# A two-layer graph kernel on one core: edge attributes loaded in pieces of four groups, fills issued more often, DVE's later loops moved by 40 instructions

## The chip, the cores and the metric

The kernel runs on one core of a Trainium2 chip. The metric is device time in microseconds of one execution; a kernel's time is the median of its runs. A profiled execution gives the trace, in which times are counted from the first instruction of the span.

## The reference, cut to what matters

There are 50,000 nodes of 128 features and 25,000 edges, sorted by their target `dst`; many edges share a target, and the targets crowd at the low node numbers.

```python
# layer 1: mean of the attributes of a node's incoming edges, two matmuls, residual, norm
sums = segment_sum(edge_attr, dst); counts = segment_sum(ones, dst)
agg  = sums / max(counts, 1)
y    = relu(concat([x, agg]) @ W1 + b1) @ W2 + b2          # 256 -> 256 -> 128
x1   = layernorm(x + y)
# layer 2: attention over incoming edges, 8 heads of 16, residual, norm
q, k, v = split(x1 @ qkv_w.T + qkv_b)
scores  = (q[dst] * k[src]) summed per head * 0.25
w       = softmax of scores over the edges of one dst
out     = layernorm(x1 + segment_sum(v[src] * w, dst) @ out_w.T + out_b)
```

## The kernel before

All work goes in groups of 512: 98 groups of nodes (NG) and 49 groups of edges (EG). Each engine has its own instruction stream, and the order of all work is written out by hand: `steps` unrolls the first groups, puts the middle into a hardware loop of eight groups per pass, and unrolls the rest. Semaphores order the engines; `stand` only adds one to a gate semaphore. The trace shows four stages.

The opening sums the attributes of edges (`attr_load`, `sums`, `mask`, `mean_act`). SP loads the attributes of one edge group, transposed to 128 features by 512 edges (256 KB), into one of four slots of `attr_sb`; the load of group g waits until the scan of group g-4 is done (`a_scan`). PE writes a mask of 0 and 1 into a PSUM bank (`mask`, L910), DVE runs a scan over mask and attributes that restarts where the target changes (L661), PE transposes the sums back (L941), ACT divides by the counts (L500), and POOL scatters the rows to `table_scratch` in HBM, 128 rows per indirect DMA (L383). That table has to be zero before: ACT issues 25 zero fills, 24 of them of 1 MB (L484, L487), four at the start, one after every fourth edge group (`ZPACE`), and the rest after the last group. SP also loads the x rows of the first four node groups in this stage.

The node stage runs over 98 node groups. SP loads x rows (L276) and the summed rows (`mean_load`, L332) into four slots of `xn` and `an`; the x load of group g waits until group g-4 has been transposed by PE and added to the result by DVE (`n_T`, `n_z`). PE transposes both (L960), ACT and DVE split each into a high and a low part (L518, L519, L733, L740), and PE multiplies (L974, L985); DVE and ACT add and normalize twice, and SP stores x1 to the table and a first form of the output. POOL, beside it, finishes its scatters and gathers the x1 rows of the edges' targets (L390).

The edge stage runs over 49 edge groups. POOL gathers the x1 rows of the edges' sources (L390, four indirect DMAs a group) and scatters the finished rows of the output ten groups later (L383, four a group). PE, ACT and DVE compute the attention with three scans a group on DVE (L807, L885, L890). The order of instructions on POOL is gathers of group g, then scatters of group g-10, without a break.

DVE has three hardware loops: over eight groups of sums, of nodes (`node_dve`) and of edges (`edge_dve`).

Of the kernel before, what the change touches and what calls it, by code (L numbers as in the profile page):

```python
# [12 lines left out]
P = 128  # L13
NODES = 50000
EDGES = 25000
TILES = 4
GROUP = TILES * P
NG = -(-NODES // GROUP)
EG = -(-EDGES // GROUP)
EPAD = EG * GROUP  # L20
# [12 lines left out]
ZNUM = -(-NODES // ZSTEP)  # L33
ZREGIONS = (0, 2, 10, ZNUM)
ZFIRST = 4
ZPACE = 4
ZTAIL = 16
SINGLE = (EG - 1) // 4 * 4 - 4
UNROLL = 8
NORM1_DVE = 1  # L40
LATE = 1
MASK_BANKS = (0, 1, 4, 5)
RCOUNT_MADE = 8
TILES_MADE = 11
# [4 lines left out]
def build(nc, x, attrT, dst_tile, next_tile, src_tile, dst_row, prev_row, first_dst, last_dst, w1, b1, w2, b2, qkv_wT, qkv_b, out_wT,  # L49
# [7 lines left out]
    with ctx:  # L57
        def sb(name, shape, dt=F32):
            return ctx.enter_context(nc.sbuf_tensor(name, shape, dt))

        def sem(name):
            return ctx.enter_context(nc.semaphore(name))
# [39 lines left out]
        attr_sb = sb("attr_sb", [P, 4, GROUP])  # L102
        sumT = sb("sumT", [P, 4, GROUP])
# [5 lines left out]

        xn = sb("xn", [P, 4, TILES, P])  # L110
        an = sb("an", [P, 4, TILES, P])
        xT = sb("xT", [P, 2, GROUP])
        aT = sb("aT", [P, 2, GROUP])
        hT = sb("hT", [P, 2, 2, GROUP])
# [55 lines left out]
        banks = [ctx.enter_context(nc.psum_tensor(f"bank{i}", [P, GROUP], F32)) for i in range(8)]  # L170
# [6 lines left out]
            e_back e_rden e_attn e_attnT e_attnTs e_o e_z e_stats e_aggr e_sd e_rs e_nb e_out e_carry scattered stored needs_in""".split()  # L177
        s = {n: sem(n) for n in names}
        attr_in = [sem(f"attr_in{k}") for k in range(4)]
        zero_out = [sem(f"zero_out{k}") for k in range(len(ZREGIONS) - 1)]  # L180
        dst_in = [sem(f"dst_in{k}") for k in range(4)]
        mean_out = [sem(f"mean_out{k}") for k in range(4)]
# [10 lines left out]
        def steps(eng, total, lag, body, begin=0):  # L193


            first = max(-(-(4 + lag) // UNROLL), begin // UNROLL) * UNROLL
            last = (total - 1) // UNROLL * UNROLL
            for g in range(begin, first):
                body(g, g % 4, g // 4)
            with eng.Fori(first // UNROLL, last // UNROLL) as i:  # L200
                for n in range(UNROLL):
                    body(i * UNROLL + n, n % 4, i * (UNROLL // 4) + n // 4)
            for g in range(last, total + lag):
                body(g, g % 4, g // 4)
# [5 lines left out]
        def wait(eng, semaphore, value):  # L210

            if not isinstance(value, int) or value > 0:
                eng.wait_ge(semaphore, value)

        def slot_count(g, k, per, back=0):

            if isinstance(g, int):
                return ((g - k) // 4 + 1 - back) * per
            return (g - k) * (per // 4) + (1 - back) * per
# [4 lines left out]
        def node_rows(t, g):  # L224
            return t[bass.ds(node_base(g), GROUP), :].rearrange("(p j) f -> p j f", j=TILES)
# [9 lines left out]
        def stand(eng, gate):  # L235

            eng.sem_inc(s[gate], 1)
# [9 lines left out]
        def _(sp):  # L247
# [1 line left out]
                sp.dma_start(t, src).then_inc(s["rows_in"], 16)  # L249
            sp.dma_start(ident[:, :], ident_c).then_inc(s["ident_in"], 16)  # L250

            def attr_load(g, k):
                wait(sp, s["a_scan"], g - 3)
                stand(sp, "gate_sp")
                sp.dma_start(attr_sb[:, k, :], attrT[bass.ds(g, 1), :, :].rearrange("g p e -> (g p) e"))\
                    .then_inc(attr_in[k], 16)

            for g in range(4):
                attr_load(g, g)
            sp.wait_ge(s["setup_c"], 5)  # L260
            sp.dma_start(bias_d.rearrange("(a k) f -> a k f", a=1),
                         bias_part[:, :, :, :].rearrange("a k b f -> a (k b) f")).then_inc(s["bias_out"], 16)
# [9 lines left out]
            def x_load(g, k):  # L272
                wait(sp, s["n_T"], g - 3)
                wait(sp, s["n_z"], g - 3)
                stand(sp, "gate_sp")
                sp.dma_start(xn[:, k, :, :], node_rows(x, g)).then_inc(node_in[k], 16)  # L276

            def edge_load(g, k, _=None):
                if not isinstance(g, int) or 4 <= g < EG:
                    attr_load(g, k)  # L280
                if isinstance(g, int) and 20 <= g < 24:
                    x_load(g - 20, k)

            for g in range(4, 8):
                edge_load(g, g % 4)
            sp.wait_ge(s["setup_v"], RESET_MADE)
            sp.dma_start(reset_d.rearrange("(p c) -> p c", p=ER), reset_bf).then_inc(s["masks_out"], 16)
            sp.wait_ge(s["bias_out"], 16)
            sp.dma_start(bias3[:, :, :], bias_d.rearrange("(k b) f -> k b f", b=2)).then_inc(s["bias_in"], 16)
            for g in range(8, 24):  # L290
                edge_load(g, g % 4)
            steps(sp, EG, 0, edge_load, begin=24)
            sp.wait_ge(s["masks_out"], 16)


# [22 lines left out]
            def mean_load(g, k):  # L318
                need = sp.value_load(need_scattered[:, bass.ds(g, 1)], min_val=1, max_val=EG)
                wait(sp, s["n_T"], g - 3)  # L320
                stand(sp, "gate_sp")
                sp.wait_ge(s["scattered"], need)
                stand(sp, "gate_sp")
                if isinstance(g, int):
                    for r in range(len(zero_out)):
                        if last_fill(node_base(g) + GROUP) > ZREGIONS[r]:
                            sp.wait_ge(zero_out[r], region_zeroed(r))
                else:
                    for r in range(len(zero_out)):
                        sp.wait_ge(zero_out[r], region_zeroed(r))  # L330
                stand(sp, "gate_sp")
                sp.dma_start(an[:, k, :, :], node_rows(table_d, g)).then_inc(node_in[k], 16)  # L332

            for q in range(4):
                mean_load(q, q)

# [35 lines left out]
        def _(pool):  # L372
# [15 lines left out]
            def gather(source, index, target, done):  # L388
                for j in range(TILES):
                    pool.indirect_dma_start(  # L390
                        out=target(j), out_offset=None, in_=source,
                        in_offset=bass.IndirectOffsetOnAxis(ap=index[:, j:j + 1], axis=0),
                        bounds_check=NODES - 1, oob_is_err=False,
                    ).then_inc(done, 16)
# [37 lines left out]
            def gather_dst(g):  # L432

                pool.wait_ge(s["stored"], pool.value_load(need_stored[:, g:g + 1], min_val=1, max_val=NG))
                wait(pool, dst_in[g % 4], slot_count(g, g % 4, 64, 1))
                stand(pool, "gate")
                gather(table_d, gather_i[:, g * TILES:(g + 1) * TILES], lambda j: rows[:, g, j, :], dst_in[g % 4])

            for g in range(EG - LATE):
                gather_dst(g)  # L440
# [6 lines left out]
            def layer1_rows(g, k, _=None):  # L447
                if inside(g, EG):
# [3 lines left out]
                    gather(table_d, src_idx[:, k, :], lambda j: xs[:, k, j, :], gathered[k])  # L452
                if isinstance(g, int) and g < LATE:
                    gather_dst(EG - LATE + g)
                h, m = g - 10, (k - 10) % 4
# [15 lines left out]
        def _(act):  # L471
# [23 lines left out]
            def mean_act(g, k, q):  # L495
                h, m = g - 1, (k - 1) % 4
                if inside(h, EG):
                    act.wait_ge(s["a_back"], h + 1)
                    for j in range(TILES):
                        i = nc.scalar.activation(rows[:, bass.ds(h, 1), j, :].rearrange("p g f -> p (g f)"),  # L500
                                                 banks[2 + m % 2][:, j * P:(j + 1) * P], ACT.Copy,
                                                 scale=rcount_t[:, bass.ds(h * TILES + j, 1)])
                    i.then_inc(s["a_mean"], 1)

            filled = ZFIRST
            for g in range(1, EG + 1):
                mean_act(g, g % 4, g // 4)
                if g % ZPACE == 0 and filled < ZNUM:
                    zero_fill(filled)
# [129 lines left out]
        def _(dve):  # L639
            V = nc.vector  # L640
# [11 lines left out]
            V.memset(start_row[:, :], 0.0)  # L652
            V.memset(eps[:, :], EPS).then_inc(s["consts_set"], 1)

            def sums(g, k, _=None):
                dve.wait_ge(s["a_same"], g + 1)
                dve.wait_ge(attr_in[k], slot_count(g, k, 16))
                wait(dve, s["a_back"], g - 3)
                wait(dve, s["a_scan"], g)
                start = 0.0 if isinstance(g, int) and g == 0 else sumT[:, (k - 1) % 4, GROUP - 1:GROUP]  # L660
                V.tensor_tensor_scan(sumT[:, k, :], banks[MASK_BANKS[k]][:, :], attr_sb[:, k, :], start,  # L661
                                     ALU.mult, ALU.add).then_inc(s["a_scan"], 1)

            dve.wait_ge(s["rows_in"], 32)
# [42 lines left out]
            dve.wait_ge(s["setup_t"], 5)  # L707
            V.tensor_scalar(needs_i[:, :], banks[6][0:1, 0:4 * P], 1.0, None, ALU.max).then_inc(s["needs_made"], 1)

            steps(dve, EG, 0, sums, begin=4)  # L710

            dve.wait_ge(s["weights_in"], 16 * 8)
            V.tensor_copy(w1_hi[:, :, :], w1_sb).then_inc(s["w1_split"], 1)
# [5 lines left out]
            def node_dve(g, k, _=None):  # L719
# [61 lines left out]
                if inside(t, NG):  # L781
                    dve.wait_ge(s["n_rs2"], t + 1)
                    V.scalar_tensor_tensor(nb2[:, kt, :], mv2[:, kt, :, 0], -1.0, rs2[:, kt, :], ALU.mult, ALU.mult)\
                        .then_inc(s["n_nb2"], 1)

            steps(dve, NG, 6, node_dve)

            for r in range(len(zero_out)):
# [115 lines left out]
        def _(pe):  # L904
            T = nc.tensor

            def mask(g, k):
                wait(pe, s["a_scan"], g - 3)
                for half in range(2):
                    i = T.matmul(banks[MASK_BANKS[k]][:, half * EROW:(half + 1) * EROW],  # L910
                                 pick_bf[0:ER, bass.ds(g * 2 + half, 1)].to_broadcast((ER, P)), same_bf,
# [173 lines left out]
```

## Time and profile before

| | |
|---|---|
| time, 3 runs | 1306.04 us median (1300.88 to 1309.93) |
| profiled execution | 1305.95 us, span 1304.1 us |
| PE, DVE, ACT, POOL busy | 81%, 81%, 70%, 63% of the span |
| mean granted TensorE clock | 0.92 |
| DMA over the span | 149 GB/s; above 300 GB/s in the first four of 40 slices |

The time of a run and the span of the trace differ by what lies before the first and behind the last instruction, 1.9 us in the profiled execution. The clock is granted in steps of 1.2 and 2.4 GHz, and 1.00 is the higher one.

### The profile page before, as it was taken

To read this page: it belongs to the slowest core of one execution; us is meant where nothing else is said; L and a number is where in the kernel's file an instruction comes from. 1 tells how busy PE (TensorE), PEld (TensorE's weight loads), DVE (VectorE), ACT (ScalarE), POOL (GpSimd) and SP (SyncE) were. 2 spreads that over 40 slices of the span, in tenths; PEclk is the share of its full clock that TensorE was granted. 3 is DMA by queue.
4 is the path that set the end of the run, shared out by engine and by line. 5 is a ranking of instruction groups with operands and counts; after the bars stand their busy time and mean duration, and the time that the engine had idled before them with its cause. 6 is when DMAs were issued, how large, how long until landed. Compare 5 with 4: busy or idle time off the path is not lost. (4 is left out here: it accounts for less than half of the span.)

```text
span 1304.1 us, 25654 instructions
## 1 busy us (share of the span) xinstructions
PE 1062.2 (81%) x5742; PEld 777.4 (60%) x5742; DVE 1053.8 (81%) x3543; ACT 913.9 (70%) x2104; POOL 826.3 (63%) x797
## 2 busy tenths in 40 slices
PE   4675899999999999999996478888677777777762
PEld 3444678888888888888885244555444444444441
DVE  6672588898898989898989198999878888888872
ACT  3663588989898989898988356666565665655582
POOL 2777777777777732112122754777777777777776
PEclk8776899999999999999999698998998998989975
DMA  8999576677777766565654311111121112121111
GB/s 304 334 344 377 144 228 218 214 222 222 234 223 232 221 212 195 185 194 191 187 192 156 87 46 34 45 46 47 50 54 50 53 52 57 50 55 55 54 41 35
DMA packets 116651, 193.67 MB, mean 149 GB/s; under 512 B 35708, under 2 KB 45506, under 8 KB 113508
## 3 DMA queue, kind: packets, MB, share of 16 engines
q1 hardware_dynamic: 86568, 123.38, 30.3%
q0 software_dynamic: 25088, 43.70, 11.6%
q10 hardware_dynamic: 4924, 25.92, 5.4%
q14 instruction: 59, 0.48, 0.1%
q8 instruction: 12, 0.20, 0.1%
HBM read 97.72 MB, written 102.72 MB: 154 GB/s over the span
## 5 line engine op out<-in xcount | busy, mean ns | idle before, releaser
L390 POOL DMA_INDIRECT rows<-table_scratch,gather_i x196 | 197.2, 1006 | 244.3 <-SPq L358 186.3
L383 POOL DMA_INDIRECT out<-an,out_idx x196 | 221.1, 1128 | 65.3 <-issue 62.2
L390 POOL DMA_INDIRECT attr_sb<-table_scratch,src_idx x196 | 209.9, 1071 | 77.7 <-issue 74.0
L383 POOL DMA_INDIRECT table_scratch<-rows,scatter_i x196 | 194.6, 993 | 75.3 <-issue 55.8
L985 PE MATMUL bank<-w_sb,hT 128*128 128x128 f32 x1568 | 201.1, 281 | 0.0
L985 PEld LDWEIGHTS bank<-w_sb,hT 128*128 128x128 f32 x1568 | 182.4, 191 | 22.2 <-issue 22.2
L534 ACT ACTIVATE o<-o,nb,rs 128x128 f32<-128x128 f32 x392 | 160.8, 487 | 0.0
L585 ACT ACTIVATE xT<-bank 128x512 f32<-128x512 f32 x49 | 29.3, 597 | 165.5 <-PE bank L1007 165.5
L549 ACT ACTIVATE hT<-bank,b_sb 128x512 f32<-128x512 f32 x196 | 122.3, 676 | 5.8 <-PE bank L974 5.8
L541 ACT ACTIVATE x<-x,nb,rs 128x128 f32<-128x128 f32 x294 | 123.1, 487 | 2.6 <-DVE nb L736 2.6
L518 ACT ACTIVATE x_hi<-bank 128x512 fp32r<-128x512 f32 x98 | 58.6, 598 | 85.1 <-PE bank L960 74.9
L1004 PE MATMUL bank<-ident,attr_sb 128*128 128x128 f32 x196 | 34.1, 301 | 81.7 <-DMA attr_sb<-table_scratch,src_idx 81.7
L1004 PEld LDWEIGHTS bank<-ident,attr_sb 128*128 128x128 f32 x196 | 23.6, 149 | 117.6 <-DMA attr_sb<-table_scratch,src_idx 89.5
L974 PE MATMUL bank<-x_hi,w_hi 128*128 128x512 f32 x196 | 85.6, 437 | 0.0
L751 DVE BATCH_NORM_STATS2 st<-x 128x6 f32<-128x128 f32 x392 | 84.6, 278 | 0.0
L733 DVE TENSOR_TENSOR x_lo<-bank,x_hi 128x512 fp32r<-128x512 f32 x98 | 67.6, 690 | 19.5 <-ACT x_hi L518 19.4
L770 DVE BATCH_NORM_STATS2 st<-o 128x6 f32<-128x128 f32 x392 | 82.1, 271 | 0.3
L661 DVE TENSOR_TENSOR_SCAN sumT<-bank,sumT,attr_sb 128x512 f32<-128x512 f32 x48 | 61.6, 1283 | 24.1 <-DMA attr_sb<-attrT 14.6
L577 ACT ACTIVATE an<-xn,nb,rs 128x128 f32<-128x128 f32 x196 | 80.2, 489 | 0.4 <-DVE nb L835 0.4
L856 DVE TENSOR_TENSOR xn<-bank,rows 128x512 f32<-128x512 f32 x49 | 33.9, 691 | 55.3 <-PE bank L1034 54.9
L974 PE MATMUL bank<-a_hi,w_hi 128*128 128x512 f32 x196 | 77.5, 396 | 0.0
L974 PE MATMUL bank<-x_hi,w_lo 128*128 128x512 f32 x196 | 77.2, 394 | 0.0
(139 smaller groups left out, 2798.2 us busy)
## 6 DMA issues: line engine op xcount, KB each, us to landing
xn<-x SPq DMA_DIRECT2D x98, 256.0 KB
an<-table_scratch SPq DMA_DIRECT2D x98, 256.0 KB
table_scratch<-x SPq DMA_DIRECT2D x98, 256.0 KB
out<-o SPq DMA_DIRECT2D x98, 256.0 KB
table_scratch<-mx ACTq DMA_DIRECT2D x24, 1024.0 KB, 7.4
attr_sb<-attrT SPq DMA_DIRECT2D x49, 256.0 KB, 4.7
reset_sb<-reset_scratch SPq DMA_DIRECT2D x49, 128.0 KB
table_scratch<-rows,scatter_i POOLq DMA_INDIRECT x196
```

What stands on the lines that cost most here:

```text
L383: pool.indirect_dma_start(out=target, out_offset=bass.IndirectOffsetOnAxis(ap=index[:, j:j + 1], axis=0), in_=source(j), in_offset=None, b ...
L390: pool.indirect_dma_start(out=target(j), out_offset=None, in_=source, in_offset=bass.IndirectOffsetOnAxis(ap=index[:, j:j + 1], axis=0), b ...
L534: i = nc.scalar.activation(o2[:, m, j, :], o2[:, m, j, :], ACT.Identity, bias=nb2[:, m, j:j + 1], scale=rs2[:, m, j:j + 1])
L541: i = nc.scalar.activation(x1[:, m, j, :], x1[:, m, j, :], ACT.Identity, bias=nb1[:, m, j:j + 1], scale=rs1[:, m, j:j + 1])
L549: i = nc.scalar.activation(hT[:, m % 2, c, :], banks[2 + 2 * (m % 2) + c][:, :], ACT.Relu, bias=b1_sb[:, c:c + 1])
L577: i = nc.scalar.activation(o3[:, m, j, :], z3[:, m, j, :], ACT.Identity, bias=nb3[:, m, j:j + 1], scale=rs3[:, m, j:j + 1])
L661: V.tensor_tensor_scan(sumT[:, k, :], banks[MASK_BANKS[k]][:, :], attr_sb[:, k, :], start, ALU.mult, ALU.add).then_inc(s["a_scan"], 1)
L733: V.tensor_tensor(x_lo[:, k % 2, :], banks[0][:, :], x_hi[:, k % 2, :], ALU.subtract)
L751: i = V.bn_stats(st1[:, kz % 2, j, :], x1[:, kz, j, :])
L770: i = V.bn_stats(st2[:, kr % 2, j, :], o2[:, kr, j, :])
L974: i = T.matmul(bank[:, :], left, right[:, m % 2, :], start=(n == 0), stop=(n == 5))
L985: i = T.matmul(bank[:, j * P:(j + 1) * P], hT[:, m % 2, c, j * P:(j + 1) * P], w2_sb[:, c, :], start=False, stop=(c == 1 and j == TILES - 1))
```

## The change

Attributes of four edge groups now come in one load of 128 rows of 8 KB (`chunk_load`), into one of two buffers in turn: `attr_sb`, and the tensor `an`, which the node stage uses later. The host lays the attributes out for that. Pieces 0 to 12 hold groups 0 to 48; piece 0 is still loaded as four parts, and piece 1 right behind it with no wait; piece c from 2 on waits until the scans of piece c-2 are done. The x loads of the first four node groups follow pieces 8 to 11. As `an` is an attribute buffer, the first `mean_load` waits for the scan of the 48th group. `ZPACE` goes from 4 to 3: one zero fill after every third edge group. DVE's sums are still a loop of eight groups per pass, with its waits written by piece. Forty increments of a gate semaphore (`PAGE_PAD`) stand ahead of DVE's node loop, so that its node loop and edge loop lie 40 instructions later in its stream.

```diff
-ZPACE = 4
+ZPACE = 3
+CHUNK = 4 * GROUP
+CHUNKS = -(-EPAD // CHUNK)
+PAGE_PAD = 40
...
+        attr_chunk = [attr_sb[:, :, :].rearrange("p a e -> p (a e)"), an[:, :, :, :].rearrange("p a j f -> p (a j f)")]
...
-            def attr_load(g, k):
-                wait(sp, s["a_scan"], g - 3)
-                stand(sp, "gate_sp")
-                sp.dma_start(attr_sb[:, k, :], attrT[bass.ds(g, 1), :, :].rearrange("g p e -> (g p) e"))\
-                    .then_inc(attr_in[k], 16)
+            def chunk_load(c):
+                wait(sp, s["a_scan"], 4 * (c - 1))
+                cols = min(CHUNK, EPAD - c * CHUNK)
+                sp.dma_start(attr_chunk[c % 2][:, 0:cols], attrT[c, :, 0:cols]).then_inc(chunk_in[c % 2], 16)
 
             for g in range(4):
-                attr_load(g, g)
+                sp.dma_start(attr_chunk[0][:, g * GROUP:(g + 1) * GROUP], attrT[0, :, g * GROUP:(g + 1) * GROUP])\
+                    .then_inc(attr_in[g], 16)
+            chunk_load(1)
...
-            for g in range(8, 24):
-                edge_load(g, g % 4)
-            steps(sp, EG, 0, edge_load, begin=24)
+            for c in range(2, CHUNKS):
+                chunk_load(c)
+                if CHUNKS - 5 <= c < CHUNKS - 1:
+                    x_load(c - CHUNKS + 5, c - CHUNKS + 5)
...
+            sp.wait_ge(s["a_scan"], 4 * (CHUNKS - 1))
             for q in range(4):
                 mean_load(q, q)
...
-            steps(dve, EG, 0, sums, begin=4)
+            for g in range(4, 8):
+                sums(g, g % 4, 0, 1)
+            with dve.Fori(1, EG // 8) as i:
+                for n in range(8):
+                    sums(i * 8 + n, n % 4, i, n // 4)
+            for g in range(EG // 8 * 8, EG):
+                sums(g, g % 4, g // 8, g // 4 % 2)
...
+            for _ in range(PAGE_PAD):
+                stand(dve, "gate_dve")
             steps(dve, NG, 6, node_dve)
```

## Rows read from the trace of the kernel before

**Rows 1.** The page, part 1: an engine's busy time, share, instructions.

```profile
PE 1062.2 (81%) x5742; PEld 777.4 (60%) x5742; DVE 1053.8 (81%) x3543; ACT 913.9 (70%) x2104; POOL 826.3 (63%) x797
```

**Rows 2.** Windows: length, then busy per engine, clock, DMA share, GB/s.

```profile
25.00:102.00 77.00, 51.98 (x259) 35.87 (x260) 57.45 (x46) 49.80 (x177) 58.72 (x60) 0.70 0.96 336
102.00:139.00 37.00, 20.55 (x106) 16.75 (x105) 8.45 (x20) 9.84 (x21) 27.74 (x29) 0.73 0.97 334
139.00:153.00 14.00, 13.82 (x70) 11.40 (x71) 6.57 (x25) 8.47 (x17) 9.56 (x10) 0.81 0.40 123
153.00:700.00 547.00, 545.15 (x3416) 454.45 (x3415) 490.19 (x2312) 485.60 (x1194) 287.79 (x287) 1.00 0.66 208
```

**Rows 3.** The query of line L661, DVE's idle time before it: us, times.

```profile
  DMA attr_sb<-attrT: 17.7, 14
```

**Rows 4.** Timeline of DVE, 17 to 70: start, length, engine, instruction, idle before.

```profile
18.21 1.28 DVE L661 TENSOR_TENSOR_SCAN sumT<-bank,sumT,attr_sb 128x512 f32<-128x512 f32 x1
...
24.46 11.11 DVE L661 TENSOR_TENSOR_SCAN sumT<-bank,sumT,attr_sb 128x512 f32<-128x512 f32 x8 [4.40 <-PE bank L941]
```

**Rows 5.** Timeline of all engines, 93.5 to 116.

```profile
99.05 2.70 DVE L661 TENSOR_TENSOR_SCAN sumT<-bank,sumT,attr_sb 128x512 f32<-128x512 f32 x2 [0.92 <-DMA attr_sb<-attrT]
...
112.86 1.33 ACTq L487 DMA_DIRECT2D table_scratch<-mx  x1
...
114.23 0.60 ACT L518 ACTIVATE x_hi<-bank 128x512 fp32r<-128x512 f32 x1 [10.13 <-issue]
...
114.86 0.69 DVE L733 TENSOR_TENSOR x_lo<-bank,x_hi 128x512 fp32r<-128x512 f32 x1 [12.07 <-ACT x_hi L518]
```

**Rows 6.** Timeline of SP, 120 to 150: its DMA issues.

```profile
128.84 0.33 SPq L276 DMA_DIRECT2D xn<-x  x1
```

**Rows 7.** Timeline of PE, 134 to 154, transposes of x rows.

```profile
139.18 1.11 PE L960 MATMUL bank<-ident,xn 128*128 128x128 f32 x4 [5.22 <-DMA xn<-x]
...
147.61 0.60 PE L960 MATMUL bank<-ident,xn 128*128 128x128 f32 x4
...
153.52 0.60 PE L960 MATMUL bank<-ident,xn 128*128 128x128 f32 x4
```

**Rows 8.** Waits of POOL, 960 to 1240: total, times, longest.

```profile
POOL out L383 <- issue: 28.1, 92, 0.3
```

**Rows 9.** Windows between PE's edge-loop branches, columns as in rows 2.

```profile
875.30:960.64 85.34, 65.49 (x297) 39.23 (x298) 75.09 (x166) 54.38 (x104) 67.05 (x61) 0.94 0.19 50
960.64:1052.12 91.48, 67.40 (x297) 39.96 (x298) 74.29 (x163) 52.79 (x102) 71.96 (x65) 0.93 0.19 51
1052.12:1142.06 89.94, 67.66 (x297) 39.68 (x298) 75.45 (x166) 54.43 (x104) 70.42 (x65) 0.92 0.21 56
1142.06:1232.77 90.71, 67.22 (x297) 39.78 (x298) 74.19 (x164) 52.78 (x102) 71.20 (x65) 0.92 0.20 54
```

**Rows 10.** Groups by line, PE weight loads, 960 to 1235: busy, mean, idle before.

```profile
L1004 PEld LDWEIGHTS bank<-ident,attr_sb 128*128 128x128 f32 x96 | 10.8, 148 | 63.1 <-DMA attr_sb<-table_scratch,src_idx 63.1
```

**Rows 11.** Issue to landing: 256 KB attribute loads, then 1 MB zero fills.

```profile
DMA to landing us min/median/max: 2.9/4.7/7.2
...
DMA to landing us min/median/max: 4.5/7.4/14.2
```

**Rows 12.** Timeline of ACT, 18 to 34.

```profile
21.48 3.20 ACT L500 ACTIVATE rows<-bank,rcount_t 128x128 f32<-128x128 f32 x12
```

**Rows 13.** Timeline of DVE, 964 to 973, around an edge-loop branch.

```profile
966.17 0.35 DVE L897 BATCH_NORM_AGGREGATE mv<-st 128x2 f32<-128x6 f32 x4
```

**Rows 14.** Waits of DVE: 263 to 690, then 960 to 1235.

```profile
DVE x L725 <- issue: 2.5, 9, 0.3
...
DVE rden L801 <- issue: 5.3, 3, 1.9
```

**Rows 15.** The page, part 3: instruction packets, MB, share.

```profile
q14 instruction: 59, 0.48, 0.1%
```

**Rows 16.** Timeline of POOL, 795 to 812: its first output scatter.

```profile
807.32 1.03 POOL L383 DMA_INDIRECT out<-an,out_idx  x1 [4.93 <-issue]
```

More of the change, by code:

```diff
@@ L179, in build @@
         attr_in = [sem(f"attr_in{k}") for k in range(4)]
+        chunk_in = [sem(f"chunk_in{k}") for k in range(2)]
         zero_out = [sem(f"zero_out{k}") for k in range(len(ZREGIONS) - 1)]
@@ L276, in x_load @@
                 sp.dma_start(xn[:, k, :, :], node_rows(x, g)).then_inc(node_in[k], 16)
[L278 to L284, printed above, removed]
-                edge_load(g, g % 4)
             sp.wait_ge(s["setup_v"], RESET_MADE)
@@ L289, in _ @@
             sp.dma_start(bias3[:, :, :], bias_d.rearrange("(k b) f -> k b f", b=2)).then_inc(s["bias_in"], 16)
-            for g in range(8, 24):
-                edge_load(g, g % 4)
-            steps(sp, EG, 0, edge_load, begin=24)
+            for c in range(2, CHUNKS):
+                chunk_load(c)
+                if CHUNKS - 5 <= c < CHUNKS - 1:
+                    x_load(c - CHUNKS + 5, c - CHUNKS + 5)
             sp.wait_ge(s["masks_out"], 16)
@@ L653, in _, with sums @@
             V.memset(eps[:, :], EPS).then_inc(s["consts_set"], 1)
-            def sums(g, k, _=None):
+            def sums(g, k, pair=0, half=0):
                 dve.wait_ge(s["a_same"], g + 1)
-                dve.wait_ge(attr_in[k], slot_count(g, k, 16))
+                if isinstance(g, int) and g < 4:
+                    dve.wait_ge(attr_in[k], 16)
+                else:
+                    dve.wait_ge(chunk_in[half], pair * 16 + half * 16)
                 wait(dve, s["a_back"], g - 3)
@@ L660, in sums @@
                 start = 0.0 if isinstance(g, int) and g == 0 else sumT[:, (k - 1) % 4, GROUP - 1:GROUP]
-                V.tensor_tensor_scan(sumT[:, k, :], banks[MASK_BANKS[k]][:, :], attr_sb[:, k, :], start,
+                V.tensor_tensor_scan(sumT[:, k, :], banks[MASK_BANKS[k]][:, :], attr_chunk[half][:, k * GROUP:(k + 1) * GROUP], start,
                                      ALU.mult, ALU.add).then_inc(s["a_scan"], 1)
@@ L1062 @@
     src_p = np.concatenate([src, np.zeros(pad, src.dtype)])
-    attr_p = np.concatenate([np.asarray(edge_attr_128), np.zeros((pad, P), np.float32)])
+    attr_p = np.concatenate([np.asarray(edge_attr_128), np.zeros((CHUNKS * CHUNK - EDGES, P), np.float32)])
     head = np.arange(P) // HD
     ins = {
-        "x": x, "attrT": attr_p.reshape(EG, GROUP, P).transpose(0, 2, 1),
+        "x": x, "attrT": attr_p.reshape(CHUNKS, CHUNK, P).transpose(0, 2, 1),
         "dst_tile": dst_p.reshape(ET, P).T, "next_tile": next_p.reshape(ET, P).T, "src_tile": src_p.reshape(ET, P).T,
```

## Prediction

> **What bounds the kernel now.** I read the busy shares first and then the stages one by one, because the shares (DVE's 81%, say) average over stages with different limits [rows 1, 2]. The windows show an opening of about 139 us in which the DMA engines are 96 to 97% busy at 334 to 336 GB/s and no engine is; then the node stage, where PE is busy 545.15 of 547 us and DVE 490.19 [rows 2]; then the edge stage (from about 710 us), where neither is full.
>
> In the opening, DVE's 49 scans take 1.28 us each and follow each other at about 1.41 us, 69 us in all, yet the last ends at 101.75; DVE waits 17.7 us for attribute loads [rows 3 to 5]. The fourth group's scan starts at 18.21 and the fifth's only at 24.46 [rows 4]; its row names PE, but the load of that group left SP only when a buffer was free, so I take the load as the late one. Behind the scans ACT still has nine zero fills to issue, about 1.3 us each, and only then converts node group 0, at 114.23, after 10.13 us in which it waited for nothing but its own issues [rows 5]. Those fills are still draining when SP asks for the x rows of node group 4 at 128.84: PE stands 5.22 us for them and starts that group at 139.18, the next at 147.61 and the one after at 153.52, which is the steady 5.9 us of the stage [rows 6, 7].
>
> In the edge stage the list of waits has no real wait of POOL: its longest idle time from 960 to 1240 is 0.3 us, the constant gap between two of its DMAs [rows 8]. Eight groups take 91.5, 89.9 and 90.7 us with 65 POOL DMAs each, 1.39 us per DMA including the gap [rows 9]. PE's weight loads wait 63.1 us on those gathers [rows 10]. So POOL's own pace bounds this stage.
>
> **The change part by part.** The sum is made against the profiled execution, 1305.95 us (span 1304.1 and 1.9 around it), practically the median of 1306.04.
>
> *Start of the sums.* Groups 4 to 7 are loaded as one 1 MB piece right behind the first four, with no buffer to wait for. A 1 MB transfer lands 4.5 to 14.2 us after its issue beside the same traffic [rows 11], so it is there by about 18. The fifth scan can then start near 20.5, but the seventh and eighth now need PE's masks, which wait for ACT (its first twelve conversions end at 24.7) [rows 12]. I put the ninth scan at 27 instead of 30.1: 3 us gained, bounds 0 and 4.4.
>
> *Pace of the sums.* Per four groups the DMA engines move 1.05 MB of attributes, 1.40 MB of fills (one per 3 groups in place of one per 4) and about 0.2 MB of scatters: 2.65 MB / 336 GB/s = 7.9 us [rows 2]. Latency gives much the same: the next piece is asked for when a buffer is free, which is when the other begins to be used, and takes the median 7.4 us of a 1 MB transfer against 5.7 us of scans [rows 11]. Bounds are 7.0 (the pace of now: the ninth scan is at 24.46 + 4 x 1.41 = 30.1 [rows 4], so 71.6 us for 41 groups) and 8.4; I take 7.5: 10.25 x 7.5 = 77 us, so the scans end at 27 + 77 = 104 instead of 101.7 (bounds 99 and 113). Waiting on loads at each fourth group is in that figure. Nothing but later scans is queued behind DVE's wait; PE's masks and transposes, ACT's conversions with the fills between them, and POOL's scatters follow the scans and slip with them.
>
> *What stands behind the sums.* The aggregate loads now share a buffer with the odd pieces and wait for the 48th scan, about 102.7 (behind that wait SP has every load of the node stage); SP then has its register load (1.1 us) and the transfer takes 2.9 to 7.2, median 4.7 [rows 11]. PE transposes group 0 at about 109, and ACT can convert at 111. ACT has 20 fills issued instead of 16 by the last group, so five remain: 5 x 1.3 = 6.5 us, free at about 111 too. Node stage start: 111.3 instead of 114.2, 2.9 us gained (bounds: 7 gained, 6 lost).
>
> *The stall at node group 4.* All bytes are the same; four fills (4.2 MB, some 12 us at 340 GB/s) have moved ahead of the stage. They would have drained by about 125, before SP asks for the x rows of group 4 at about 126. The 5.22 us of PE go, and of the 8.4 - 5.9 = 2.5 us that the next group was late I take 0.8, as part of it is PE's clock, granted at 0.81 from 139 to 153 [rows 2, 6]: 6 us gained, bounds 0 and 7.7. What is late next is PE itself.
>
> *SP.* It issues 13 attribute DMAs instead of 49. Behind its waits stand the x loads of the first node groups and the aggregate loads; the x loads are needed only near 109, at no cost. POOL's scatters run far ahead of what the aggregate loads need; no row shows SP waiting for them.
>
> *Forty increments ahead of DVE's node loop.* Four small DVE instructions start 0.067 us apart (0.35 us for four of 150 ns) [rows 13], so 2.7 us. DVE has nothing to do from its weight split (near 105) to its first x_lo at about 112 (today it idles 12.07 us there [rows 5]): free; without that cover 2.7 us.
>
> *Where DVE's loops lie.* At each taken branch of the edge loop DVE idles up to 1.9 us with no releaser, three times, 5.3 us in all, ahead of L801; at each of the nine of the node loop 0.3 us, ahead of L725 [rows 14]. Both bodies are 270 instructions in the trace's records, their heads 843 apart, so the difference is where they lie. The profile's page lists 59 instruction packets of 0.48 MB, 8 KB each [rows 15]. I expect the idle times of the edge loop to go; the gain is 0, since POOL is not waiting for DVE (bounds 0 and 16 us, below).
>
> The Trainium skill (Runtime: NRT & Kernel Launch, section Instruction fetch mechanics) says that an engine holds two blocks of 256 instructions and that a taken branch outside them stalls on a fetch. By that rule a body of 270 fits unless its head lies in about the last 13 places of a block. The edge loop does, so the node loop's head lies at 168 to 180 (843 is three blocks and 75); moved by 40 and the few by which the loop of sums may differ, it comes to 208 to 225 and the edge loop's to 27 to 45: both fit, and the rule agrees with the rows as they are. The other way is rival C, weighed below from the rows alone.
>
> Sum: -2.9 - 6.0 + 0 + 0 = -8.9, so **1297 us**.
>
> **The rivals.** A, *the sums take longer than is won*: if a piece costs 8.4 us (latency and transfer in turn, fills competing), the scans end at 113, the node stage starts 6 us later than now, and the stall's 6 us only pay for it: 1306. For it: one piece of lookahead instead of three groups, and full DMA engines. Against it: larger packets, and less waiting at the start.
>
> B, *DVE's idle times at the edge branches do count*: PE's loop took 85.3 us for its eight groups before the first such branch, and 91.5, 89.9 and 90.7 after them [rows 9]. If that is DVE's doing, 3 x 5.4 = 16 us go as well: 1281. Against it stand POOL's gaps, never over 0.3 us [rows 8], and PE's waits on its gathers; the faster eight groups used up gathers made ahead, since POOL's scatters only began at 807.32 [rows 16].
>
> C, *the node loop is moved to where its branch must fetch*: the edge loop's pause is 1.9 us of work that was already queued (from the branch at 964.6 to 966.5 [rows 13]) and up to 1.9 idle, 3.8 in all; the node loop has about 0.3 us queued, so DVE would stand 3.5 us at each of nine branches. PE has no idle time there, and DVE is 90% busy [rows 2]. It decides as soon as DVE's pause outlasts the work that PE holds ready: up to 9 x 3.5 = 31 us, 1328, slower than before. Against it: of the kernel's twelve loops (three each on PE, DVE and SP, two on ACT, one on POOL) one shows such pauses, so a loop put down anew has about one chance in twelve.
>
> D, *the shift misses and the edge loop keeps its idle times*: the time of the forecast, 1297, as they are hidden; it only changes the profile.
>
> **How the numbers follow.** Forecast with D: 0.54, reaching from 1290 to 1303 (terms at their bounds: both gains full, 1291; half of each, 1302). A: 0.20, 1303 to 1310. B: 0.14, 1277 to 1289. C: 0.09, 1312 to 1330. Something else 0.03. The range leaves out C and most of the far half of B: 1284 to 1309. One per cent, about what a measurement of this kernel tells from no change, lies at 1293 and 1319: faster gets B and the lower end of the forecast, 0.30; slower most of C, 0.08; same 0.62.
>
> **What the profile after would show.** Right: the fifth scan near 20.5; DVE waiting for loads at every fourth group, some 1 to 2 us; the last scan at 99 to 108; five ACT fills behind it; ACT's first x_hi at 108 to 114; no wait of PE on xn at node group 4; PE's groups 5.9 us apart from then on; L801 without idle time at edge branches, while eight edge groups still take 90 to 91 us. Wrong: a last scan after 112 (A); eight edge groups in 85 to 87 us (B); an idle time over 1 us at L725 every 47 us and node groups of more than 6.1 us (C). The forecast fails too if PE stands at group 4 although the fills ended early, which would mean that something other than their traffic held that load.

## The result and the profile after

| | before | after |
|---|---|---|
| time, median of 11 runs each | 1306.06 us (1300.88 to 1309.93) | 1293.15 us (1288.79 to 1298.82) |
| span of the profiled execution | 1304.1 us | 1289.0 us |
| ratio of the times | | 0.9903, 95% interval 0.9886 to 0.9919 |

The change saves 12.9 us, about 1%. The forecast was 1297. The two profiled spans differ by 15.1 us, so some 2 us of what the traces show is scatter between executions.

The page of the kernel after: busy time and share per engine (against rows 1), the DMA rows of the 40 slices (digits are tenths of busy share), and the instruction packets (against rows 15).

```profile
PE 1058.7 (82%) x5742; PEld 775.2 (60%) x5742; DVE 1053.3 (82%) x3543; ACT 913.1 (71%) x2104; POOL 824.3 (64%) x797
...
DMA  9999576667777775656564221112211222122111
GB/s 341 366 391 312 165 222 214 226 212 229 226 226 232 223 223 189 199 180 203 179 200 152 71 46 38 42 44 49 50 53 51 53 55 55 50 56 57 53 40 35
...
q14 instruction: 43, 0.35, 0.1%
```

Every engine's busy time is as before to within 0.4%; only waits have gone. Fewer instruction packets were fetched: 43 in place of 59.

Windows of the kernel after, columns as in rows 2:

```profile
25.00:102.00 77.00, 51.19 (x254) 35.37 (x252) 53.28 (x42) 48.67 (x174) 58.72 (x61) 0.72 0.98 376
102.00:126.00 24.00, 17.27 (x84) 14.33 (x84) 6.34 (x11) 9.04 (x20) 18.16 (x19) 0.69 0.92 319
126.00:139.00 13.00, 13.00 (x81) 10.80 (x80) 7.08 (x29) 7.63 (x15) 9.60 (x11) 1.00 0.50 146
139.00:153.00 14.00, 14.00 (x91) 11.51 (x90) 12.48 (x58) 10.64 (x26) 10.90 (x11) 1.00 0.54 167
153.00:700.00 547.00, 539.76 (x3381) 449.75 (x3379) 490.83 (x2324) 487.30 (x1202) 287.17 (x285) 1.00 0.68 209
```

Two things are to be seen here. From 25 to 102 us the DMA engines move 376 GB/s in place of 336 [rows 2], with the share of busy time hardly changed (0.98 and 0.96). And the heavy traffic ends earlier: before, the engines were 97% busy until 139; now they are at half load from 126 on, and PE is busy without a gap from there, at the higher clock, where it had 0.81 from 139 to 153.

DVE's idle time before its scans, from the query of that line (us, times; against rows 3), and its scans from the fifth to the twelfth:

```profile
  DMA attr_sb<-attrT: 15.5, 5
  DMA an<-attrT: 5.8, 4
```

```profile
20.15 2.70 DVE L664 TENSOR_TENSOR_SCAN sumT<-bank,sumT,an 128x512 f32<-128x512 f32 x2 [0.50 <-PE bank L921]
23.24 2.70 DVE L664 TENSOR_TENSOR_SCAN sumT<-bank,sumT,an 128x512 f32<-128x512 f32 x2 [0.39 <-PE bank L921]
29.91 5.47 DVE L664 TENSOR_TENSOR_SCAN sumT<-bank,sumT,attr_sb 128x512 f32<-128x512 f32 x4 [3.97 <-DMA attr_sb<-attrT]
```

The waits are fewer and longer, 21.3 us in 9 where there were 17.7 in 14. The fifth scan starts at 20.15 (24.46 before [rows 4]), but the ninth at 29.91, as before.

The end of the sums and the start of the node stage, from the timeline of all engines, 93.5 to 116 (against rows 5):

```profile
95.30 5.53 DVE L664 TENSOR_TENSOR_SCAN sumT<-bank,sumT,an 128x512 f32<-128x512 f32 x4 [1.42 <-DMA an<-attrT]
...
100.97 1.28 DVE L664 TENSOR_TENSOR_SCAN sumT<-bank,sumT,attr_sb 128x512 f32<-128x512 f32 x1
...
106.50 1.09 PE L971 MATMUL bank<-ident,xn 128*128 128x128 f32 x4 [3.08 <-DMA an<-table_scratch]
...
108.36 1.32 ACTq L487 DMA_DIRECT2D table_scratch<-mx  x1
...
109.73 0.60 ACT L518 ACTIVATE x_hi<-bank 128x512 fp32r<-128x512 f32 x1 [5.13 <-issue]
```

The last scan ends at 102.25 (101.75 before), yet ACT's last fill starts at 108.36 in place of 112.86 and its first `x_hi` at 109.73 in place of 114.23. Five fills stood behind the last scan where there were nine. PE's groups 4, 5 and 6 (against rows 7), on the timeline of PE from 124 to 150:

```profile
129.70 0.60 PE L971 MATMUL bank<-ident,xn 128*128 128x128 f32 x4
...
135.61 0.60 PE L971 MATMUL bank<-ident,xn 128*128 128x128 f32 x4
...
141.52 0.60 PE L971 MATMUL bank<-ident,xn 128*128 128x128 f32 x4
```

No bracket stands behind group 4 any more, where it read 5.22 us of waiting for x rows, and the groups are 5.9 us apart from the start. Group 6 is transposed at 141.52 in place of 153.52. That is the change's whole effect: 12.0 us early here, and the last `x_hi` of the node stage, at 682.8 in place of 694.2 us, is still 11.4 early. Of the other 3.7 us between the spans, 2.6 lie in the edge stage (517.0 us from the first to the last scan that writes `sumT` from `pv`, 519.6 before), and I count them as scatter: the first eight experiments below gave 513.9 to 520.6, the kernel after with another fill pace both the lowest of them (513.9) and 517.2.

DVE's waits in the node loop, and POOL's in the edge stage (950 to 1230), against rows 14 and 8:

```profile
DVE x L734 <- issue: 2.5, 9, 0.3
```

```profile
POOL out L383 <- issue: 29.3, 96, 0.3
```

The node loop's row is the old one. The edge loop's row on `rden` (5.3 us) is no longer in the list; POOL's longest idle time is the same 0.3 us, and PE's eight-group passes there take 86.3, 90.3, 89.1 and 87.0 us, where rows 9 have 85.3, 91.5, 89.9 and 90.7. The last of them is as short as rival B wanted, but with the idle times back (the first experiment below) the passes take 84.2, 88.7, 88.7 and 89.7 us, and with them gone from the kernel before (the second) 88.0, 87.8, 91.1 and 91.6: they scatter by some 4 us either way.

### The profile page after: what moved, and what is told of

It is laid out like the page before. It is cut to its first block and busy times, and to the rows that moved or that the text cites. A ratio compares the mean times of both kernels' runs of the same rounds, so it can differ in the third digit from the quotient of the medians.

```text
span 1289.0 us, 25548 instructions
## 1 busy us (share of the span) xinstructions
PE 1058.7 (82%) x5742; PEld 775.2 (60%) x5742; DVE 1053.3 (82%) x3543; ACT 913.1 (71%) x2104; POOL 824.3 (64%) x797
## 5 line engine op out<-in xcount | busy, mean ns | idle before, releaser
L383 POOL DMA_INDIRECT out<-an,out_idx x196 | 216.4, 1104 | 64.1 <-issue 61.1
L985 PE MATMUL bank<-x_lo,w_hi 128*128 128x512 f32 x196 | 76.5, 391 | 0.0
## 6 DMA issues: line engine op xcount, KB each, us to landing
table_scratch<-mx ACTq DMA_DIRECT2D x24, 1024.0 KB, 10.7
```

The source lines that it names most:

```text
L383: pool.indirect_dma_start(out=target, out_offset=bass.IndirectOffsetOnAxis(ap=index[:, j:j + 1], axis=0), in_=source(j), in_offset=None, b ...
L985: i = T.matmul(bank[:, :], left, right[:, m % 2, :], start=(n == 0), stop=(n == 5))
```

## The experiments

Times are medians; a ratio is to the kernel before on the same chip, with its 95% interval.

### The forty increments: off, alone, 128, 80

```diff
-PAGE_PAD = 40
+PAGE_PAD = 0
```

> The changed kernel without the forty increments, so that DVE's node and edge loops lie where they lay before. Theory (POOL's own pace hides DVE's pauses in the edge stage): the 1.6 to 1.9 us idle times ahead of the first reciprocal are back at the three edge branches, 5 us in all, and the time is that of the changed kernel, 1293, within 2 us. Rival B (the pauses count): 1293 + 12 to 16 = 1305 to 1309; in part: 1295 to 1299, as the edge stage of the changed kernel's trace is some 4 us shorter than before.

1293.65 us, 0.9919 [0.9901, 0.9938]: the time of the changed kernel. Waits of DVE and POOL in the edge stage:

```profile
DVE rden L812 <- issue: 5.4, 3, 2.0
```

```profile
POOL out L383 <- issue: 29.3, 96, 0.3
```

The idle times at the edge branches are back, 58 instruction packets are fetched, and POOL and the time don't notice. The forty increments do what they say and are worth nothing. This trace also shows PE at node group 4 with the same five late fills as in the kernel after:

```profile
129.33 0.66 PE L971 MATMUL bank<-ident,xn 128*128 128x128 f32 x4 [1.16 <-DMA xn<-x]
```

So the stall there is gone in one execution and 1.2 us long in another.

The forty increments put on the kernel before:

```diff
+            for _ in range(40):
+                stand(dve, "gate_dve")
             steps(dve, NG, 6, node_dve)
```

> The kernel before with forty increments ahead of DVE's node loop and nothing else changed. Theory: the idle times at the edge branches go, 1306 within 2 us, and eight edge groups still take 90 to 91 us. Rival B: 1290 to 1294; in part: 1301 to 1303.

1305.29 us, 1.0001 [0.9985, 1.0017], 44 packets in place of 59, and no row on `rden` among DVE's waits. So the shift has no price and no gain on either kernel, to within 2 us here and 3 us on the kernel after, and rival B is out. Now a shift of 128, which is a whole piece if instructions are fetched 128 at a time and half of one if 256 at a time:

```diff
-PAGE_PAD = 40
+PAGE_PAD = 128
```

> The changed kernel with 128 increments. Theory (places 128 apart): both loops lie as before the change with respect to them, so the three idle times ahead of the edge loop's first reciprocal are back, as hidden as ever, and the increments themselves take 8.6 us where DVE has some 7 us of nothing to do: 1293 to 1297. Rival (blocks of 256): no idle time at the edge branches; same time.

1295.5 us, 0.9917 [0.9886, 0.9949]. DVE's waits, node loop and edge loop, and the page's packets:

```profile
DVE rden L812 <- issue: 4.9, 3, 1.7
...
DVE x L734 <- issue: 2.6, 9, 0.3
```

```profile
q14 instruction: 59, 0.48, 0.1%
```

A shift of 128 gives the picture of a shift of 0: pauses at the edge branches, none at the node branches. So the pattern repeats at 128 instructions. The Trainium skill (Runtime: NRT & Kernel Launch, Instruction fetch mechanics) has blocks of 256 instructions in 16 KiB, by which this shift would have moved the edge loop's head to the middle of a block and ended its pauses; the rows decide for pieces of 8 KB, the size of the instruction packets in the profile (0.48 MB / 59), which are 128 instructions at the 64 bytes that 16 KiB for 256 comes to. What the same section says of a taken branch whose target isn't held, that it stalls on a fetch, the trace bears out: idle times and packets come and go together.

The increments themselves were not hidden in this run:

```profile
114.90 0.69 DVE L742 TENSOR_TENSOR x_lo<-bank,x_hi 128x512 fp32r<-128x512 f32 x1 [11.62 <-issue]
```

From the end of DVE's weight split (103.3) to its first `x_lo` it is 11.6 us for the 128 of them, about 0.09 us each, though ACT had its `x_hi` ready at 110.3. That is 4.5 us later than the 110.36 of the kernel after, and PE transposes node group 1 at 116.34 in place of 111.79. The median (2.4 us above the kernel after) has room for about half of it.

```diff
-PAGE_PAD = 40
+PAGE_PAD = 80
```

> The changed kernel with eighty increments in place of forty. From the times of the instruction packets in the traces, DVE fetches 128 instructions at a time, at places that lie 92 and 220 instructions behind the head of the node loop before the change and 17 and 145 behind that of the edge loop; the edge loop's last instruction lay 4 short of the next such place, and its branches fetched anew. Theory: moved by 80, the node loop of 270 reaches such a fourth place and fetches at each of its nine taken branches: idle times ahead of L734 of 1 to 3 us, nine times, and as PE has no slack there, 5 to 31 us more, best guess 15: 1308. The edge loop has none. Rival (blocks of 256 and two of them held): nothing fetches, 1293.

1341.38 us, 1.0276 [1.0238, 1.0313]: slower than before, rival C in the flesh, and slower than the 31 us at most that I had expected. DVE's waits in the node stage, two of them on the timeline around a branch, PE's wait behind them, and a window to lay beside that of the kernel after:

```profile
DVE x L734 <- issue: 31.2, 17, 4.1
DVE nb L745 <- issue: 8.2, 9, 1.4
```

```profile
308.65 0.69 DVE L734 TENSOR_TENSOR x<-bank,xn 128x512 f32<-128x512 f32 x1 [3.87 <-issue]
...
311.04 0.16 DVE L745 SCALAR_TENSOR_TENSOR nb<-mv,rs 128x4 f32<-128x4 f32 x1 [1.03 <-issue]
```

```profile
312.49 1.09 PE L971 MATMUL bank<-ident,xn 128*128 128x128 f32 x4 [3.20 <-DMA xn<-x]
```

```profile
153.00:700.00 547.00, 516.10 (x3163) 428.13 (x3161) 455.18 (x2138) 453.73 (x1114) 280.94 (x277) 0.98 0.63 197
```

At each of nine branches DVE stands 3.5 to 4.5 us and then 0.8 to 1.4; a pass of eight groups takes 51.4 us on the mean in place of 47.25, and the last `x_hi` falls at 720.7 in place of 682.8. PE loses the time one step later: SP's load of x rows waits for DVE to free their slot, and PE stands 2.7 to 3.8 us at each branch, at eight of the nine for that load. That is 38 us in the trace, whose execution took 1327.89; it was the fastest of five, and what the median has above it no trace shows.

The packets count the same thing: 43 with no pausing loop, 58 with the edge loop's three pausing branches, 88 with the node loop's nine; five packets for each.

### The fills and the pieces, one at a time

The kernel before, with only the denser fills:

```diff
-ZPACE = 4
+ZPACE = 3
```

> The kernel before with one zero fill after every third edge group. Theory (the pieces of four groups pay for the denser fills, and both are needed): the scans end 5 to 10 us later, at 107 to 112, since a packet of a fill is four times one of an attribute load; ACT is free 5 us after, the node stage starts at 114 to 120, PE no longer stands at node group 4, and the sum is -6 to +2 us: 1300 to 1308. Rival (the pace of the fills alone is the gain): 1294 to 1297 with the scans ending at 102 to 104.

1296.51 us, 0.9945 [0.9924, 0.9966]. Its window, last long run of scans, first `x_hi` and PE's group 4:

```profile
25.00:102.00 77.00, 49.89 (x244) 33.96 (x243) 51.81 (x42) 45.75 (x163) 58.73 (x60) 0.69 0.98 358
```

```profile
104.49 4.12 DVE L661 TENSOR_TENSOR_SCAN sumT<-bank,sumT,attr_sb 128x512 f32<-128x512 f32 x3 [1.25 <-PE bank L941]
...
115.61 0.60 ACT L518 ACTIVATE x_hi<-bank 128x512 fp32r<-128x512 f32 x1 [4.66 <-issue]
...
135.46 0.61 PE L960 MATMUL bank<-ident,xn 128*128 128x128 f32 x4
```

The scans end at 108.6, 7 us later than before, and the node stage starts 1.4 us later (115.61 against 114.23). But the fills are out of the way and PE does not stand at group 4: 135.46 in place of 139.18, with the spacing of 5.9 us from there. The fills' move alone is a gain of 7 us, all of it the stall. The expectation had the scans right and the time wrong: it is in the rival's range, since the 7.6 us of the stall (32.8 us from `x_hi` of group 0 to that of group 6, 40.4 before) outweigh 1.4 us of a later start.

The kernel after, with the fills as before:

```diff
-ZPACE = 3
+ZPACE = 4
```

> The changed kernel with one zero fill after every fourth edge group as before. Theory: the scans end 4 to 8 us earlier than in the changed kernel, at 94 to 98, but nine fills remain and ACT is free 12 us later, so that the node stage starts at 107 to 111, about as in the changed kernel; PE stands at node group 4 again, for 3 to 5 us: 1293 + 2 to 6 = 1295 to 1299. Rival (the pieces alone are the gain, and fills don't matter): 1288 to 1293.

1302.87 us, 0.9995 [0.9975, 1.0014], 4 us above what was expected. Its scans end at 99.5, 2.7 us earlier than with the denser fills, and it is no faster than the kernel before. First `x_hi` and group 4 of its profiled execution:

```profile
110.14 0.60 ACT L518 ACTIVATE x_hi<-bank 128x512 fp32r<-128x512 f32 x1 [8.27 <-issue]
...
133.24 0.91 PE L971 MATMUL bank<-ident,xn 128*128 128x128 f32 x4 [3.38 <-DMA xn<-x]
```

That execution was the fastest of its twelve (1297.49), and the median lies 5 us above it. The same kernel again:

> The changed kernel with one fill per four groups once more, for a second look: its first profiled run, 1297.5, was the fastest of its twelve (median 1302.9). Theory: a typical run is some 5 us longer in the opening alone, by a later start of the node stage or a longer stand of PE at node groups 4 and 5, for which the nine late fills are the cause; the node and edge stages are as long as in the first look, within 2 us each.

1300.42 us, with the scans ending at 101.6:

```profile
112.18 0.60 ACT L518 ACTIVATE x_hi<-bank 128x512 fp32r<-128x512 f32 x1 [8.27 <-issue]
...
140.39 1.11 PE L971 MATMUL bank<-ident,xn 128*128 128x128 f32 x4 [7.69 <-DMA xn<-x]
```

Nine fills still stand behind the scans. ACT spends 8.3 us on them, and their traffic holds the x rows of group 4 for 3.4 to 7.7 us, so what the pieces win ahead is in the median lost at the stall. Even denser fills:

```diff
-ZPACE = 3
+ZPACE = 2
```

> The changed kernel with one zero fill after every second edge group, so that all 25 are issued by group 42. Theory: the scans end 6 to 10 us later than in the changed kernel, near 110, ACT is free at once, the node stage starts at 113 to 117 as the aggregate loads come after the 48th scan, and there was no stall left at group 4 to win: 1293 + 3 to 7 = 1296 to 1300. Rival (earlier fills always pay): 1288 to 1292.

1307.85 us, 1.0011 [0.9991, 1.0031]. All fills are issued before the sums end, and the scans starve:

```profile
113.57 5.53 DVE L664 TENSOR_TENSOR_SCAN sumT<-bank,sumT,an 128x512 f32<-128x512 f32 x4 [3.73 <-DMA an<-attrT]
...
119.23 1.28 DVE L664 TENSOR_TENSOR_SCAN sumT<-bank,sumT,attr_sb 128x512 f32<-128x512 f32 x1
...
125.06 0.60 ACT L518 ACTIVATE x_hi<-bank 128x512 fp32r<-128x512 f32 x1 [2.19 <-PE bank L971]
```

The scans end at 120.5, some 10 us later than expected: this is rival A and more (it had 113), reached by one step more of the same setting. Of the three values, 3 is the one at which the fills delay the sums little and hold PE at group 4 for no more than 1.2 us.

### Why the pieces help beside dense fills

The kernel after, with each piece (from the second on) as four DMAs of 256 KB, that is rows of 2 KB in place of 8 KB, at the same moments into the same buffers:

```diff
-                sp.dma_start(attr_chunk[c % 2][:, 0:cols], attrT[c, :, 0:cols]).then_inc(chunk_in[c % 2], 16)
+                for a in range(0, cols, GROUP):
+                    sp.dma_start(attr_chunk[c % 2][:, a:a + GROUP], attrT[c, :, a:a + GROUP]).then_inc(chunk_in[c % 2], 16)
```

> The changed kernel with each piece of four groups asked for as four DMAs of 256 KB, with rows of 2 KB, instead of one of 1 MB with rows of 8 KB; buffers, waits and fills as in the changed kernel. Theory (the packets are what keeps the scans' pace beside the denser fills, as a fill's packet is four times as long and the engines alternate): the scans end at 107 to 114 instead of 102.3, and the time is 1293 + 4 to 9 = 1297 to 1302. Rival (only the lookahead of a whole piece counts, the packets don't): scans end at 101 to 104, 1291 to 1295.

1302.59 us, 0.9974 [0.9956, 0.9993]:

```profile
25.00:102.00 77.00, 41.66 (x227) 29.49 (x226) 47.19 (x38) 42.24 (x151) 57.96 (x59) 0.78 0.92 339
```

```profile
99.74 5.47 DVE L665 TENSOR_TENSOR_SCAN sumT<-bank,sumT,attr_sb 128x512 f32<-128x512 f32 x4 [6.33 <-DMA attr_sb<-attrT]
...
111.02 1.28 DVE L665 TENSOR_TENSOR_SCAN sumT<-bank,sumT,attr_sb 128x512 f32<-128x512 f32 x1
```

The order of work, the buffers and the bytes are those of the kernel after, and 9 of its 12.9 us are gone: the scans end at 112.3 in place of 102.3, the rate in the window falls from 376 to 339 GB/s. So the pieces gain nothing by the early request and the fewer waits as such; it takes the one DMA of 8 KB rows. Compared with the run of only denser fills, which has 2 KB rows too but a wait for every group, coarse waits with small rows rather cost: its scans ended at 108.6 and its window had 358 GB/s, and its ratio was 0.9945 against 0.9974 here, a difference hardly larger than their intervals allow.

Two things changed at once, though, the rows and the number of issues, and the issues are not free:

```profile
24.28 3.10 SPq L261 DMA_DIRECT2D attr_sb<-attrT  x4
```

SP takes 1.9 to 4.2 us for the four issues of a whole piece (pieces 2 to 11), where one issue takes 0.33 to 0.36, and DVE waits for all four. How much of the 9 us is rows and how much is issues no run here separates. The DMA engines' busy share fell too, from 0.98 to 0.92; at an equal share the rates would be 384 and 368 GB/s, so less than half of the fall from 376 to 339 goes with the bytes moved per busy time, and the rest with engines that stood idle. The Trainium skill (DMA: Bandwidth & Descriptors, Queues, rings and completion order) says that a DMA engine takes turns between its queues packet by packet. By that rule, if a packet holds as many rows of either kind, attributes in 2 KB rows beside fills in 8 KB rows (1 MB from 128 partitions) get fewer bytes a turn. The later ends of the sums agree with it, but no row here shows a turn, and the issues are a rival to it.

### The last five fills spread over the first node groups

```diff
-            for z in range(filled, ZNUM):
-                zero_fill(z)
+            late = list(range(filled, ZNUM))
...
+                if isinstance(g, int) and late:
+                    for _ in range(1 if g else 2):
+                        zero_fill(late.pop(0))
```

> The changed kernel with its five late fills not ahead of ACT's first node group but between the first four: two behind the conversions of group 0, one behind each of the next three. Theory: ACT converts group 0 as soon as PE has transposed it, at 107 to 108 instead of 109.7, and the fills end some 4 to 8 us later, near the request for the x rows of group 4: 1290 to 1294, a gain of 0 to 3. Rival (fills beside the first groups hold the loads of groups 4 and 5 again, as in the kernel before): 1295 to 1300.

1293.76 us, 0.9902 [0.9882, 0.9922], the time of the kernel after. PE's group 0 and ACT's first `x_hi`:

```profile
108.35 1.08 PE L973 MATMUL bank<-ident,xn 128*128 128x128 f32 x4 [3.96 <-DMA an<-table_scratch]
...
110.33 0.60 ACT L517 ACTIVATE x_hi<-bank 128x512 fp32r<-128x512 f32 x1 [4.76 <-PE bank L973]
```

ACT no longer waits for its own issues but for PE, and PE for the summed rows, so the node stage starts no earlier; and the last fill leaves at 127.41. With five fills left, their issues on ACT are covered but for some 1 us by the load of the summed rows: in the kernel after, PE's transposes of group 0 ended at 108.4 and ACT was free at 109.7. The time met the expectation, its mechanism did not: `x_hi` came at 110.33, not 107 to 108. No version here beats the kernel after.

## Why the prediction was right, and where it was off

**The stall at group 4 (6 us): right, and 1.5 us too small.** From `x_hi` of group 0 to that of group 6 it is 32.9 us in place of 40.4, 7.5 us less. PE stands for no x rows, and SP asks for them at 125.17, 0.8 us from the time given. The cause is the fills moved ahead, shown from both sides: the kernel before with them alone has no stall, the kernel after without them has it. What was too small is the share put down to PE's clock, 0.8 of 2.5 us. Before, the granted clock was mostly at the lower level (1.2 GHz) behind the wait, 0.55 on the mean from 139 to 145:

```profile
139.00:145.00 6.00, 5.83 (x19) 4.96 (x20) 1.09 (x4) 2.88 (x5) 3.39 (x4) 0.55 0.36 131
```

With no wait it stays at the higher one, 1.00 from 126 on. The size is that of one pair of traces; in the run without increments the same distance is 34.4 us, 6 us less than before.

**Start of the node stage (2.9 us): right in sign, measured 4.5, for other reasons than worked out.** Two terms under it were wrong and cancelled. The ninth scan was put at 27 and came at 29.91: the third piece, asked for at 20.40, took 9.5 us to land (the median of the attribute loads in this trace is 9.2, where the forecast took the 7.4 of rows 11). The term of 3 us was nothing. The pace was put at 7.5 us for four groups, with the rate held at 336 GB/s; from the ninth scan to the end it was (102.25 - 29.91) / 10.25 = 7.06 us, near the bound of 7.0. The step that failed is the rate: it assumed that the change moves no more bytes a second, and it moved 376 GB/s, by which 2.65 MB take 7.05 us. With it the sums ended at 102.3, not 104; that two errors of opposite sign left so little is luck. Behind them ACT's last fill ended at 109.7 in place of the 111 forecast. PE's wait for the summed rows, put as late as 109, was over at 106.50.

**The increments and the fetches (0 and 0): right.** The idle times at the edge branches went and nothing moved; both single-change kernels say so to within 3 us. Their own time was put too low, at 0.067 us each: the run with 128 shows 0.09, so 3.6 us for forty, still covered by DVE's idle time here. That D, a shift that misses, would do no harm is the reading of the run without increments.

**Rival A (1306): wrong for this kernel, its mechanism real.** From the ninth scan to the end a piece took 7.75 us in the run with four parts (sums end at 112.3) and 8.66 us with fills at every second group (120.5), so only the second reaches its 8.4 us.

**Rival B (1281): fell** by the runs without the increments and with them alone.

**Rival C (up to 1328): did not occur, but exists.** At a shift of 80 it cost 38 us in the trace and 48 in the medians, against 9 x 3.5 = 31 estimated: the pause was 3.8 us on the mean at L734, and a second one of 0.9 us at L745 had not been seen. Of the shifts 0, 40, 80 and 128, one put the node loop there.

**The rule of blocks of 256** gave the right outcome for the shift of 40 for a wrong reason: the pieces are of 128. That the forecast of no harm held was in this part luck.

**What the sum of the parts hides.** By ratios the fills alone gave -7.2 us, the pieces alone -0.7, both -12.7. The pieces' worth appears only with dense fills: they keep the sums from paying for them (102.3 against 108.6). The excess over the sum of the two, 4.8 us, is only just more than their intervals allow (about 4.3 us taken together), but the stage times show it in the same place.

## What to carry to other kernels

Where two streams of DMAs share saturated engines, give the one on the critical path few DMAs with rows as long as the other's: here one DMA of 8 KB rows in place of four of 2 KB moved 376 GB/s in place of 339 and gave 9 us, while asking for four groups at once in small rows gained nothing. Follow a backlog of background transfers to where it ends: a fill that hides nothing and disturbs nothing during one stage can still hold the first small load of the next. And treat the place of a hardware loop in its stream as a hazard, not a gain: an edit of tens of instructions ahead of a loop can cost 4 us at each of its branches, 38 us in all here, so read the idle time marked as issue at a loop's branches after each such edit.

## What the runs showed of the hardware that I had not expected

- DVE's instructions come in pieces of 8 KB, and the pattern of pauses repeats at 128 instructions (shifts of 0 and 128 alike, 40 and 80 different). The profile's page lists another instruction queue too, q8 with 12 packets of 0.20 MB, about 16 KB each, and doesn't say whose it is. A pausing branch fetches five of the 8 KB packets; DVE then stands 3.8 us and 0.9 us more on the mean in the loop where little is queued, and 1.6 to 1.8 us in the one where more is (4.9 to 5.4 us in three).
- The 1 MB fills' median time to land grew from 7.4 to 10.7 us with the change, while the total rate rose from 336 to 376 GB/s. A transfer's latency says little of the rate at such a load.
- With the same kernel, PE's wait for the x rows at group 4 was 3.38 us in one execution and 7.69 in another, and their spans differed by 2.8 us. A single trace of this kernel places a wait well and sizes it badly.
